# The first pair of rows of a decoder layer taken row by row from the statistics of z on, with a second expert in one-row items and six small constants made later

## The chip, the cores and the metric

One core of one Trainium2 chip runs the whole kernel. The metric is the device time of one execution in microseconds (us). The kernel before took 176.7 us, the median of three runs (176.66, 176.70 and 177.38).

## The reference, cut to what matters

The input is `x`, 4 batch rows of 256 positions by 128 features. Three blocks follow one another, each with a residual and a layer norm:

```python
x = layernorm(x + attn(x))     # gated linear recurrence (HGRN), then a gated MLP
x = layernorm(x + xattn(x, ctx))   # cross attention, 256 keys, padding mask
x = layernorm(x + ffn(x))      # 8 experts, the top 2 weighted by a softmax

def bitlinear(x, w):           # inputs rounded to 8 bits per row, weights to -1, 0, 1
    xn = x * rsqrt(mean(x * x) + eps)
    s = 127 / max(abs(xn))
    return round(xn * s) / s @ ternary(w).T
# attn: i, f, g = bitlinear(rmsnorm(x), w_i / w_f / w_g); h_t = f_t * h_(t-1) + i_t
#       res = bitlinear(rmsnorm(h) * swish(g), w_o) + x
#       gate, y = split(bitlinear(rmsnorm(res), w_gate)); z = swish(gate) * y
#       return res + bitlinear(z, w_down)            # z is 352 wide
# ffn:  h = gelu(x @ W1[e] + b1[e]); out = sum_e weight[e] * (h @ W2[e] + b2[e])
```

The kernel works out all eight experts for every position and weights them with gates that are zero outside the top two.

## The kernel before, in words

The 1024 positions are 8 tiles of 128, two to a batch row. Everything up to z is made in two units of two rows each (`PT` = 4 tiles). From the product with `w_down` on, the work goes by three late parts (`LATE_ROWS` = 1, 1, 2): row 0, row 1, and rows 2 and 3 together. `LATE_STAGES` names the stages that go by these parts; in the kernel before they begin with `down`. So the statistics of z (`z_var`, `z_inv`), the rounding of z (`quant_z`) and its dequantisers are made once for a unit, and a late part takes its share of them.

The expert layer is a list of items, (first tile, end tile, expert). `ITEMS` holds 17: expert 0 for row 0 (item 0), expert 0 for row 1 (item 1), experts 1 to 7 for rows 0 and 1 together (items 2 to 8), and all eight experts for rows 2 and 3 (items 9 to 16). `BY_ROW` = 2 is the number of one-row items. The stage `fc1:n:c` makes chunk c (128 of 512 hidden units) of item n with three f16 products (the weights and x are each split into a high and a low part), `gelu:n:c` takes it through ScalarE into SBUF, `fc2:n:j` makes tile j of the second product, and `combine:n` adds it to the accumulator on VectorE. Items below `SPLIT_FROM` = 5 use plain f32 for the second product; later ones split the hidden values into f16 halves by `high` (ScalarE or VectorE) and `low` (GpSimd or VectorE).

The order of work on every engine is written out by hand in `ORDER`: a list of stages for PE, ACT, DVE and Pool. Each engine goes through its own list in order, and semaphores join them; nothing overtakes. `warm:n` is n idle products that write only to a spare PSUM bank. The lists are what the change rewrites.

The early stages, in the order of the chain: `in_u`, `in_peak`, `in_var`, `in_q` (norm and rounding of x); `means`, `mean_w`, `round`, `turn_w` (mean of a weight, its scale, its rounding to three values, its transpose, by parts 0 to 2); `in_deq`; `if` (products for i and f), `sigmoids`, `swish`, `scan`; `g`, `gain`; `o`, `out_peak`, `out_var`, `out_q`, `res`; `mlp_peak`, `mlp_var`, `mlp_q`; `gate0` to `gate3` (one tile each: two products, Silu or Tanh on ScalarE, a product on VectorE that gives z); `zsq0` to `zsq3` (sum of squares on ScalarE, peak on VectorE); `z_var`, `z_inv`, `quant_z`, `z_q0` to `z_q3` (transposes of the rounded z). The late ones: `down`, `x1`, `scores`, `softmax`, `turn`, `attend`, `ln2`, `x2`, `x2_lo`, `x2_t`, then `router`, `weigh`, `turn_gates` and `bias2`. The lower case names `gram`, `sum_w`, `total_w`, `root_w`, `scale_w`, `whigh` and `wlow` stand for the scaling and splitting of the expert weights, and `key_masks` for the padding mask. A power of a half (the roots and inverse roots of the norms) is worked out on GpSimd.

The function `ternary_scales` (line 945 on) makes the scale of a weight part and, for part 0, six small constants behind it (`half_mean`, `f_gain`, `f_base`, `neg_gain`, `omf_bias`, `omf_scale`, lines 960 to 967). GpSimd makes `u` of the second unit at line 657 and the sum of residual and x at line 678.

Of the kernel before, what the change touches and what calls it, by code (L numbers as in the profile page):

```python
# [152 lines left out]
def made_by(where, n, c):  # L153
# [10 lines left out]
        warm:13 means:0 warm:9 turn_w:0 means:1 warm:17 means:2 warm:5 in_q:0 in_deq:0 turn_w:1 warm:1 if:0 warm:7  # L164
        g:0 warm:4 in_q:1 in_deq:1 warm:1 o:0 if:1 ctx:0 warm:18 ctx:1 turn_w:2 out_q:0 g:1 turn_small warm:1 res:0
        gram:0 vw:0 vw:1 warm:6 sum_w:0 warm:7 mlp_q:0 warm:2 gate0:0 gate1:0 warm:3 gate2:0 gate3:0 gram:1 warm:18
        z_q0:0 z_q1:0 z_q2:0 z_q3:0 sum_w:1 down:0 o:1 down:1 warm:13 x1:0 warm:1 scores:0 warm:5 x1:1 turn:0
        scores:1 attend:0 warm:1 turn:1 warm:2 attend:1 warm:3 out_q:1 x2:0 warm:2 fc1:0:0 fc1:0:1 warm:1 x2:1
        fc1:0:2 res:1 fc1:0:3 fc1:1:0 router:0 fc1:1:1 fc2:0:0 fc1:1:2 fc1:1:3 fc2:0:1 fc1:2:0 fc2:1:0 fc1:2:1
        turn_gates:0 fc1:2:2 fc1:2:3 bias2:0 fc2:1:1 fc1:3:0 fc1:3:1 fc2:2:0 fc2:2:1 mlp_q:1 fc2:2:2 gate0:1 gate1:1  # L170
        fc1:3:2 fc1:3:3 fc2:2:3 gate2:1 fc1:4:0 fc1:4:1 gate3:1 fc2:3:0 fc2:3:1 fc1:4:2 fc1:4:3 fc2:3:2 fc2:3:3
        fc2:4:0 z_q0:1 z_q1:1 z_q2:1 z_q3:1 fc1:5:0 fc1:5:1 down:2 fc1:5:2 fc2:4:1 fc1:5:3 fc1:6:0 fc2:4:2 fc2:4:3
        fc1:6:1 x1:2 fc1:6:2 fc1:6:3 scores:2 fc1:7:0 fc1:7:1 turn:2 fc2:5:0 attend:2 fc2:5:1 fc1:7:2 fc1:7:3
# [1552 lines left out]
```

## Time and profile before

| | |
|---|---|
| median of three runs | 176.7 us (176.66 to 177.38) |
| the profiled execution | 177.44 us, its span 175.6 us |
| granted TensorE clock | 0.996 of full speed |
| TensorE (PE) busy | 160.7 us, 92% of the span |
| ScalarE (ACT) busy | 134.1 us, 76% |
| VectorE (DVE) busy | 132.9 us, 76% |
| GpSimd (POOL) busy | 71.1 us, 40% |

The span runs from the first to the last instruction; 1.84 us of the profiled execution lie outside it. PE's busy time holds the idle products of `warm` too. A row of the timeline below gives the start, the time, the engine, the line, the operation, what it writes and reads, the shape, and in brackets the idle time ahead of it and what ended that. The time of several merged instructions (xN) is from the start of the first to the end of the last. Two instructions behind one another on an engine overlap by some tens of nanoseconds, so what one costs its queue is the step from start to start.

### The profile page before, as it was taken

To read this page: it belongs to the slowest core of one execution; us is meant where nothing else is said; L and a number is where in the kernel's file an instruction comes from. 1 tells how busy PE (TensorE), PEld (TensorE's weight loads), DVE (VectorE), ACT (ScalarE), POOL (GpSimd) and SP (SyncE) were. 2 spreads that over 40 slices of the span, in tenths; PEclk is the share of its full clock that TensorE was granted. 3 is DMA by queue.
4 is the path that set the end of the run, shared out by engine and by line. 5 is a ranking of instruction groups with operands and counts; after the bars stand their busy time and mean duration, and the time that the engine had idled before them with its cause. 6 is when DMAs were issued, how large, how long until landed. Compare 5 with 4: busy or idle time off the path is not lost.

```text
span 175.6 us, 4030 instructions
## 1 busy us (share of the span) xinstructions
PE 160.7 (92%) x1425; PEld 116.3 (66%) x1425; DVE 132.9 (76%) x433; ACT 134.1 (76%) x319; POOL 71.1 (40%) x76
## 2 busy tenths in 40 slices
...
DMA packets 11141, 7.17 MB, mean 41 GB/s; under 512 B 906, under 2 KB 10098, under 8 KB 11122
## 3 DMA queue, kind: packets, MB, share of 16 engines
...
q10 hardware_dynamic: 960, 0.46, 1.0%
...
HBM read 6.40 MB, written 0.52 MB: 39 GB/s over the span
## 4 chain that ended last, share of the span: by engine, by line
PE 68%; DVE 16%; ACT 8%; issue 3%; DMA 3%; POOLq 0%; POOL 0%; DVEq 0%; ACTq 0%
PE Y L1670 8%; PE H L1641 8%; PE H L1646 8%; PE H L1642 8%; PE Y L1672 6%; PE Y L1674 6%; PE Y L1673 6%; ACT junk L763 3%; DMA xt<-in_x 3%; PE Y L1625 2%; PE B L1436 1%; PE A L1551 1%; DVE q_d L1070 1%; PE A L1593 1%; PE A L1538 1%
## 5 line engine op out<-in xcount | busy, mean ns | idle before, releaser
L883 ACT ACTIVATE hid<-H,b_T,w_in_scale 128x512 f32<-128x512 f32 (+1 forms) x64 | 46.9, 759 | 11.3 <-PE H L1646 9.1
L697 POOL TENSOR_TENSOR wide<-hid,h_hi 128x512 f16<-128x512 f32 x35 | 41.6, 1212 | 20.6 <-ACT h_hi L891 13.1
L1672 PE MATMUL Y<-w_hi,h_hi 128*128 128x128 f16 x176 | 30.8, 219 | 0.0
L1673 PE MATMUL Y<-w_lo,h_hi 128*128 128x128 f16 x176 | 30.8, 219 | 0.0
L1674 PE MATMUL Y<-w_hi,wide 128*128 128x128 f16 x176 | 30.8, 219 | 0.0
L1625 PE MATMUL Y<-idle 128*128 128x384 bf16 x140 | 28.2, 342 | 0.0
L1641 PE MATMUL H<-x_hi,w_hi 128*128 128x512 f16 (+1 forms) x64 | 23.9, 373 | 0.1
L1646 PE MATMUL H<-x_lo,w_hi 128*128 128x512 f16 (+1 forms) x64 | 23.8, 372 | 0.0
L1642 PE MATMUL H<-x_hi,w_lo 128*128 128x512 f16 (+1 forms) x64 | 23.8, 372 | 0.0
L1306 DVE TENSOR_TENSOR wide<-hid,h_hi 128x512 f16<-128x512 f32 x13 | 11.2, 865 | 13.0 <-ACT h_hi L891 13.0
L891 ACT ACTIVATE h_hi<-hid 128x512 f16<-128x512 f32 x32 | 18.6, 621 | 2.2 <-PE Y L1674 2.1
L1625 PEld LDWEIGHTS Y<-idle 128*128 128x128 bf16 x140 | 14.4, 106 | 8.8 <-issue 2.4
L1672 PEld LDWEIGHTS Y<-w_hi,h_hi 128*128 128x128 f16 x176 | 17.3, 98 | 2.7
L1673 PEld LDWEIGHTS Y<-w_lo,h_hi 128*128 128x128 f16 x176 | 17.2, 98 | 2.5
L1674 PEld LDWEIGHTS Y<-w_hi,wide 128*128 128x128 f16 x176 | 17.2, 98 | 0.0
L1670 PEld LDWEIGHTS Y<-w_sb,hid 128*128 128x128 f32 x128 | 15.6, 192 | 1.1 <-ACT hid L883 0.2
L1670 PE MATMUL Y<-w_sb,hid 128*128 128x128 f32 x128 | 16.2, 276 | 0.0
L1324 DVE SCALAR_TENSOR_TENSOR acc<-Y,gate_s,acc 128x128 f32<-128x128 f32 x44 | 12.3, 342 | 2.4 <-PE Y L1674 1.8
L1646 PEld LDWEIGHTS H<-x_lo,w_hi 128*128 128x128 f16 x64 | 6.3, 98 | 7.1
L650 POOL TENSOR_TENSOR rstd<-lnv,minus_half 128x2 f32<-128x2 f32 (+1 forms) x6 | 4.9, 818 | 14.6 <-DVE lnv L1088 14.6
L1018 DVE SCALAR_TENSOR_TENSOR w_lo<-w_sb,w_up,w_hi 128x1024 f16<-128x1024 f32 x8 | 10.0, 1281 | 0.0
L1641 PEld LDWEIGHTS H<-x_hi,w_hi 128*128 128x128 f16 x64 | 6.3, 99 | 4.1 <-ACT hid L883 1.2
...
## 6 DMA issues: line engine op xcount, KB each, us to landing
...
```

Of the source, the lines that this page charges most:

```text
L697: v.tensor_tensor(h_lo[:, n % 2, c, 0:cols], hid[:, n % 2, c, 0:cols], h_hi[:, n % 2, c, 0:cols], ALU.subtract).then_inc(h_lo_pool, 1)
L883: a.activation(hid[:, n % 2, c, 0:cols], fc1_bank(n, c)[:, 0:cols], ACT.Gelu, scale=w_in_scale[:, g, 0, l:l + 1], bias=b1_T[:, e * CHUNKS ...
L891: a.activation(h_hi[:, n % 2, c, 0:cols], hid[:, n % 2, c, 0:cols], ACT.Copy).then_inc(h_hi_act, 1)
L1324: v.scalar_tensor_tensor(acc[:, t, :], bank, gate[:, t, e:e + 1], acc[:, t, :], ALU.mult, ALU.add).then_inc(combined, 1)
L1625: t_.matmul(warm, idle[:, 0:P], idle[:, 0:3 * P], start=True, stop=True)
L1641: t_.matmul(bank, w_hi[0][:, e, cols], x_hi, start=True, stop=False)
L1642: t_.matmul(bank, w_lo[0][:, e, cols], x_hi, start=False, stop=False)
L1646: t_.matmul(bank, w_hi[0][:, e, cols], x_lo, start=False, stop=True).then_inc(fc1_done, 1)
L1670: last = t_.matmul(bank, hid[:, n % 2, c, cols], w_sb[1][:, e, rows], start=(c == 0), stop=(c == CHUNKS - 1))
L1672: t_.matmul(bank, h_hi[:, n % 2, c, cols], w_hi[1][:, e, rows], start=(c == 0), stop=False)
L1673: t_.matmul(bank, h_hi[:, n % 2, c, cols], w_lo[1][:, e, rows], start=False, stop=False)
L1674: last = t_.matmul(bank, h_lo[:, n % 2, c, cols], w_hi[1][:, e, rows], start=False, stop=(c == CHUNKS - 1))
```

## The change

Three things are changed, and all four order lists are rewritten.

1. `z_var`, `z_inv` and `quant_z` become late stages: they are made for row 0, for row 1 and for rows 2 and 3. Tile 0 of the first unit gets banks of its own for its gate products; tiles 1 to 3 share one pair, so `gate2` waits for z of tile 1 and `gate3` for z of tile 2. The wait of `x1:0` for all four z transposes goes.
2. `ITEMS` has 18 items: experts 0 and 1 as one-row items (0: row 0, expert 0; 1: row 0, expert 1; 2 and 3: row 1), `BY_ROW` = 4, `SPLIT_FROM` = 6. Two one-row items share a Y bank, and `combine` of the first waits for the second product of both.
3. The six constants leave `ternary_scales` and become a step `gains` of their own on VectorE, two steps later.

No DMA is added, removed or moved.

```diff
-LATE_STAGES = ("down", "x1", ...
+LATE_STAGES = ("z_var", "z_inv", "quant_z", "down", "x1", ...
-SPLIT_FROM = 5
-ITEMS = [(0, 2, 0), (2, 4, 0)] + [(0, 4, e) for e in range(1, EXPERTS)] + [(4, 8, e) for e in range(EXPERTS)]
-BY_ROW = 2
+SPLIT_FROM = 6
+ITEMS = ([(0, 2, 0), (0, 2, 1), (2, 4, 0), (2, 4, 1)] + [(0, 4, e) for e in range(2, EXPERTS)]
+         + [(4, 8, e) for e in range(EXPERTS)])
+BY_ROW = 4
 ...
 ORDER "PE", after (from turn_w:0 to the first combines):
+        warm:13 means:0 warm:1 means:1 warm:8 turn_w:0 warm:1 turn_w:1 warm:9 means:2 warm:4 in_q:0 in_deq:0 ctx:0
 ...
+        res:0 vw:0 vw:1 gram:0 o:1 warm:17 mlp_q:0 sum_w:0 warm:1 gate0:0 gate1:0 warm:6 gate2:0 warm:5 gate3:0
+        gram:1 warm:1 z_q0:0 z_q1:0 warm:1 down:0 warm:1 z_q2:0 warm:1 z_q3:0 warm:6 down:1 x1:0 warm:1 scores:0
+        warm:6 turn:0 sum_w:1 warm:1 x1:1 attend:0 scores:1 warm:9 turn:1 x2:0 warm:1 attend:1 fc1:0:0 fc1:0:1
+        fc1:0:2 out_q:1 fc1:0:3 fc1:1:0 fc1:1:1 res:1 x2:1 fc2:0:0 fc1:1:2 fc1:1:3 fc2:0:1 fc1:2:0 fc1:2:1
+        router:0 fc2:1:0 fc1:2:2 fc1:2:3 fc2:1:1 fc1:3:0 fc2:2:0 fc1:3:1 fc1:3:2 fc2:2:1 fc1:3:3 turn_gates:0
 ...
 ORDER "ACT", after:
+        in_u:0 round:0 round:1 turn_w:0 in_u:1 round:2 turn_w:1 in_q:0 in_deq:0 sigmoids:0 in_q:1 g:0 in_deq:1 ctx:0
 ...
+        zsq0:0 zsq1:0 gate2:0 o:1 gate3:0 zsq2:0 zsq3:0 quant_z:0 z_q0:0 z_q1:0 whigh:0:0 quant_z:1 out_var:1 z_q2:0
+        z_q3:0 whigh:1:0 x1:0 softmax:0 turn:0 x1:1 whigh:0:1 whigh:1:1 softmax:1 turn:1 x2:0 gelu_table gelu:0:0
+        x2_t:0 gelu:0:1 gelu:0:2 out_q:1 gelu:0:3 gelu:1:0 gelu:1:1 x2:1 whigh:0:2 gelu:1:2 gelu:1:3 x2_t:1 gelu:2:0
 ...
 ORDER "DVE", after:
+        in_u:0 means:0 means:1 mean_w:0 in_peak:0 gains mean_w:1 in_var:0 round:0 round:1 means:2 mean_w:2 in_q:0
+        round:2 in_deq:0 in_peak:1 in_var:1 if:0 in_q:1 swish:0 scan:0 gain:0 if:1 o:0 out_peak:0 in_deq:1 out_var:0
+        out_q:0 swish:1 res:0 mlp_peak:0 scan:1 mlp_var:0 vw:0 vw:1 gram:0 mlp_q:0 key_masks total_w:0 gain:1
+        gate0:0 gate1:0 zsq1:0 zsq0:0 z_var:0 gate2:0 zsq2:0 scale_w:0 gate3:0 z_inv:0 zsq3:0 quant_z:0 z_var:1 o:1
+        out_peak:1 z_inv:1 quant_z:1 down:0 gram:1 x1:0 out_var:1 down:1 scores:0 wlow:0:0 x1:1 turn:0 wlow:1:0
+        ln2:0 scores:1 x2:0 out_q:1 x2_lo:0 total_w:1 turn:1 ln2:1 x2:1 scale_w:1 wlow:1:1 x2_lo:1 wlow:0:1 res:1
 ...
-        GATE_BANKS = (((A[0], B[0]), (H[0], H[1])), ((A[1], B[1]), (A[0], B[0])))
+        GATE_BANKS = (((A[0], H[0]), (B[0], H[1]), (B[0], H[1]), (B[0], H[1])), ((A[1], B[1]), (A[0], B[0]), (A[1], B[1]), (A[0], B[0])))
-        FC1_BANKS = ((A[0], H[0]), (B[0], H[1]))
+        FC1_BANKS = ((A[0], Y[1][:].rearrange("p j d -> p (j d)")), (A[0], H[0]), (B[0], H[0]), (B[0], H[0]))
 ...
-                if part == 0:
-                    dve.wait_ge(lb_loaded, 16)
-                    step.mark(v.tensor_scalar(half_mean[:], wmean[:, 0:2], 0.5, None, ALU.mult))
 ...
+            def gains():
+                dve.wait_ge(lb_loaded, 16)
+                step.mark(v.tensor_scalar(half_mean[:], wmean[:, 0:2], 0.5, None, ALU.mult))
 ...
+                elif stage == "quant_z":
+                    dve.wait_ge(inv_ready, k + 1)
+                    for t in range(LATE_TILE0[k], LATE_TILE0[k + 1], 2):
+                        v.tensor_scalar(late_z_tile(q_z, t), late_z_tile(z, t), wholes["inv_z"][:, t:t + 1], ROUND, ALU.mult,
+                                        ALU.add).then_inc(qz_vec, 1)
 ...
-                        dve.wait_ge(fc2_done, n + 1)
+                        dve.wait_ge(fc2_done, n // 2 * 2 + 2 if n < BY_ROW else n + 1)
 ...
                 elif stage == "x1":
-                    if k == 0:
-                        pe.wait_ge(qT_moved["z"], TILE0[1])
                     transpose_late(LATE_B[k], x1[k], x1_ready, k).then_inc(x1T_ready, 1)
```

## Rows read from the trace of the kernel before

**Rows 1.** Windows: the busy time of each engine by stage, then PEclk, DMA share, GB/s

```profile
6.00:33.00 27.00, 23.52 (x164) 15.27 (x163) 22.84 (x87) 20.52 (x83) 6.13 (x6) 1.00 0.70 209
33.00:64.90 31.90, 28.50 (x219) 19.48 (x216) 29.79 (x108) 26.34 (x76) 11.13 (x12) 1.00 0.00 1
69.23:170.20 100.97, 100.35 (x1004) 76.67 (x1002) 74.96 (x221) 82.27 (x152) 48.82 (x42) 1.00 0.02 4
```

**Rows 2.** Timeline, 8.8 to 15 us: DVE, POOL and PE around the first roundings

```profile
8.86 0.15 DVE L967 TENSOR_SCALAR omf_scale<-omf_bias 128x1 f32<-128x1 f32 x1
8.93 1.65 DVE L974 TENSOR_SCALAR wraw<-wraw 128x128 f32<-128x128 f32 x2
...
10.85 0.16 DVE L1048 SCALAR_TENSOR_TENSOR var_in<-ssu_in,tail_in 128x4 f32<-128x4 f32 x1
...
14.77 0.87 DVE L1070 TENSOR_SCALAR q_d<-u,inv_in 128x128 f32<-128x128 f32 x4
...
8.62 0.54 POOL L641 TENSOR_SCALAR gw_half<-norm_w 128x128 f32<-128x128 f32 x1 [5.48 <-DMA norm_w<-in_L_attn_g_norm_w]
9.24 1.26 POOL L657 TENSOR_TENSOR u<-xt,norm_w 128x512 f32<-128x512 f32 x1
...
10.96 2.92 PE L1625 MATMUL Y<-idle 128*128 128x384 bf16 x17
13.72 0.28 PE L1398 MATMUL Y<-wabs,ones 128*128 128x2 f32 x2
```

**Rows 3.** Timeline, 22 to 39 us: DVE from the scan to the MLP, and POOL

```profile
22.30 1.27 DVE L1144 TENSOR_TENSOR_SCAN deq_bc<-wide 128x256 f32<-128x256 f32 x2
...
35.31 0.16 DVE L1048 SCALAR_TENSOR_TENSOR var_mlp<-ssu_mlp,tail_mlp 128x4 f32<-128x4 f32 x1 [0.35 <-ACT junk L763]
35.40 0.69 DVE L982 TENSOR_TENSOR gram<-Y,ident 128x512 f32<-128x512 f32 x1
...
37.32 0.50 DVE L1056 SCALAR_TENSOR_TENSOR step_mlp<-root_mlp,peakq_mlp 128x4 f32<-128x4 f32 x1
...
36.53 1.27 POOL L678 TENSOR_TENSOR xt<-res,xt 128x512 f32<-128x512 f32 x1
```

**Rows 4.** Timeline, 41 to 60 us: DVE from z to the second layer norm

```profile
41.03 0.58 DVE L1196 SCALAR_TENSOR_TENSOR wide<-B,deqg,wide 128x352 f32<-128x352 f32 x1 [0.22 <-ACT wide L824]
...
52.28 0.60 DVE L1093 TENSOR_SCALAR q_d<-u,mv,rstd 128x128 f32<-128x128 f32 x2 [0.17 <-POOL rstd L650]
...
59.57 0.61 DVE L1283 SCALAR_TENSOR_TENSOR u<-A,rsum,q_d 128x128 f32<-128x128 f32 x2 [0.31 <-PE A L1593]
...
62.68 0.60 DVE L1093 TENSOR_SCALAR xt<-u,mv,rstd 128x128 f32<-128x128 f32 x2
```

**Rows 5.** Timeline, 57 to 69 us: PE and ACT at the start of the experts

```profile
57.94 0.60 PE L1576 MATMUL B<-ctx_T,x_T 128*128 128x256 f32 x2
58.37 1.05 PE L1593 MATMUL A<-vw,wide 128*128 128x128 f32 x8
...
64.90 0.27 PE L1641 MATMUL A<-x_hi,w_hi 128*128 128x256 f16 x1 [0.78 <-ACT x_hi L868]
...
67.99 1.06 PE L1538 MATMUL A<-wr_sb,x_T 128*128 128x8 f32 x8
...
69.23 0.94 PE L1670 MATMUL Y<-w_sb,hid 128*128 128x128 f32 x7
...
57.47 0.60 ACT L864 ACTIVATE wide<-H 128x512 f32<-128x512 f32 x1 [0.25 <-PE H L1583]
...
62.50 1.28 ACT L898 ACT_TABLE_LOAD   x1
...
64.38 0.38 ACT L868 ACTIVATE x_hi<-H 128x256 f16<-128x256 f32 x1
```

**Rows 6.** Groups of 65 to 176 us on ACT: busy, mean ns, idle before

```profile
L883 ACT ACTIVATE hid<-H,b_T,w_in_scale 128x512 f32<-128x512 f32 x60 | 44.7, 772 | 10.6 <-PE H L1646 8.6 <-PE Y L1670 1.7
...
L883 ACT ACTIVATE hid<-H,b_T,w_in_scale 128x256 f32<-128x256 f32 x4 | 2.2, 560 | 0.6 <-PE H L1646 0.6
```

More of the change, by code:

```diff
@@ L47 @@
 LATE_TILE0 = tuple(row * TILES for row in LATE_ROW0)
-LATE_STAGES = ("down", "x1", "scores", "softmax", "turn", "attend", "ln2", "x2", "x2_lo", "x2_t")
+LATE_STAGES = ("z_var", "z_inv", "quant_z", "down", "x1", "scores", "softmax", "turn", "attend", "ln2", "x2", "x2_lo", "x2_t")
 ALL_TILES = BATCH * TILES
@@ L163 @@
     "PE": """
[L164 to L173, printed above, removed]
@@ L198 @@
-    "DVE": """
-        in_u:0 means:0 in_peak:0 means:1 mean_w:0 round:0 in_var:0 mean_w:1 means:2 mean_w:2 in_q:0 round:1 round:2
-        in_peak:1 in_var:1 if:0 in_deq:0 in_q:1 swish:0 scan:0 gain:0 if:1 o:0 out_peak:0 in_deq:1 out_var:0 out_q:0
-        key_masks res:0 mlp_peak:0 mlp_var:0 gram:0 vw:0 mlp_q:0 vw:1 total_w:0 swish:1 gate0:0 gate1:0 zsq0:0
-        zsq1:0 gate2:0 gate3:0 scale_w:0 zsq3:0 zsq2:0 z_var:0 gram:1 z_inv:0 quant_z:0 scan:1 gain:1 down:0 o:1
-        x1:0 total_w:1 down:1 out_peak:1 scores:0 x1:1 scale_w:1 wlow:0:0 turn:0 out_var:1 scores:1 ln2:0 turn:1
-        out_q:1 x2:0 ln2:1 x2_lo:0 x2:1 x2_lo:1 res:1 router:0 wlow:1:0 weigh:0 mlp_peak:1 mlp_var:1 scale_gates:0
-        wlow:0:1 bias2:0 combine:0 combine:1 mlp_q:1 wlow:1:1 wlow:0:2 gate0:1 zsq0:1 gate1:1 zsq1:1 gate2:1 gate3:1
-        zsq2:1 zsq3:1 z_var:1 combine:2 z_inv:1 quant_z:1 wlow:1:2 wlow:1:3 wlow:0:3 down:2 combine:3 x1:2 high:5:0
-        high:5:1 combine:4 high:5:2 scores:2 high:5:3 high:6:0 low:5:3 high:6:1 high:6:2 turn:2 ln2:2 high:6:3 x2:2
-        low:6:3 high:7:0 high:7:1 x2_lo:2 combine:5 high:7:2 high:7:3 low:7:3 high:8:0 high:8:1 high:8:2 combine:6
-        router:1 high:8:3 low:8:3 combine:7 weigh:1 low:9:3 combine:8 final:0 low:10:3 final_apply:0 bias2:1
-        scale_gates:1 combine:9 low:11:3 combine:10 low:12:3 combine:11 low:13:3 combine:12 low:14:3 combine:13
-        low:15:3 combine:14 low:16:2 low:16:3 combine:15 combine:16 final_apply:1""",
@@ new lines @@
+        router:0 fc2:1:0 fc1:2:2 fc1:2:3 fc2:1:1 fc1:3:0 fc2:2:0 fc1:3:1 fc1:3:2 fc2:2:1 fc1:3:3 turn_gates:0
+        fc2:3:0 bias2:0 fc1:4:0 mlp_q:1 fc1:4:1 fc1:4:2 gate0:1 gate1:1 fc1:4:3 fc2:3:1 gate2:1 fc1:5:0 gate3:1
+        fc1:5:1 fc2:4:0 fc1:5:2 fc2:4:1 fc2:4:2 fc1:5:3 fc1:6:0 fc2:4:3 fc2:5:0 z_q0:1 z_q1:1 z_q2:1 z_q3:1 fc2:5:1
+        down:2 fc1:6:1 fc2:5:2 fc1:6:2 fc1:6:3 fc2:5:3 fc1:7:0 fc1:7:1 x1:2 fc1:7:2 fc1:7:3 scores:2 fc1:8:0 fc1:8:1
+        turn:2 fc2:6:0 attend:2 fc1:8:2 fc1:8:3 fc2:6:1 fc2:6:2 fc1:9:0 fc1:9:1 fc2:6:3 fc1:9:2 x2:2 fc1:9:3 fc2:7:0
```

191 lines of the change are left out of this document (109 added, 82 removed).

## The prediction

> **What bounds the kernel now.** I read the windows first. From 69.23 to 170.20 us TensorE is busy in 100.35 of 100.97 us, while ScalarE is busy in 82.27 and VectorE in 74.96 [rows 1]. So the last 101 us are TensorE's own work. What the change does there counts only if it adds products, or makes TensorE wait. Ahead of it, from 33.00 to 64.90, VectorE is busy in 29.79 of 31.90 us; TensorE's 28.50 there are largely idle products that fill waits [rows 1]. So the front is a chain through VectorE's list, and a stage comes earlier only if VectorE's list ahead of it gets shorter. The timeline gives the points that join the two: the first expert product at 64.90, after a wait of 0.78 for the high half of x on ScalarE, and the first second product (fc2:0:0) at 69.23 [rows 5]. The end of the kernel is therefore the start of the dense stretch, plus the TensorE work that is still to do there. I follow the new lists from stage to stage and ask how late fc2:0:0 comes, and what TensorE has behind it by then.
>
> **Part 1, the first 30 us (constants made later, lists rewritten).** Before, VectorE clips the first weights at 8.93; the pair takes 1.65 us, because the second clip ends only at about 10.6, just behind POOL's 1.26 us product from 9.24 to 10.50 [rows 2]. In the new list the peak, the constants, the scale of part 1 and `in_var:0` come ahead of these clips. The constants take the same 0.7 us, only elsewhere. The clips would be due at about 9.9, POOL's product still holds them to 10.5, and they and the two clips of part 1, now right behind them, end at 11.1. That is where the sums of part 2 start, 0.3 earlier than before. On TensorE these sums stood behind 17 idle products of 2.76 us (10.96 to 13.72) [rows 2]; now they stand behind turn_w:1 (ScalarE's move ends at about 11.55, the transposes take 0.25) and 9 idle products: 11.8 + 9 x 0.162 = 13.27 instead of 13.72. The rounding of x (14.77) follows it: 0.45 earlier, and with the constants' order and `in_deq` shifted off the path, 0.5 earlier at `out_q:0`.
> This holds if the small operations of `in_var:0` (128x4) run while POOL's product does. The nearest row, a 128x1 operation with an immediate, took 0.15 us inside POOL's operation of 8.62 [rows 2], so I take that. The other bound is the clip beside it: held to 10.5 too, they put everything from here on 0.52 later (the variance is then ready at 10.85, as before, the clips behind it end at 11.3 instead of 11.1, then means:2 at 13.82).
> The key masks (1.3 us) leave the place behind `out_q:0` and `swish:1` (1.1) takes it; both hide under TensorE and ScalarE there.
>
> **Part 2, to the gates.** The scan of unit 1 (two, 1.27 merged, 1.19 as a step [rows 3]) now stands between the MLP's peak and its variance. Before, the variance waited 0.35 for ScalarE and was at 35.31 [rows 3]. The peak now ends 0.5 + 0.1 earlier, at 34.1; + 1.19 for the scan, + 0.2 for two small steps: 35.53. The front's gain is spent, +0.22. Behind it stand vw:0, vw:1 and the gram (0.60 + 0.60 + 0.72 + 0.61 = 2.53 as steps, by 0.69 us for each [rows 3]), longer than the root on POOL. Before, one vw and the gram stood there and the step after them took 0.50, held until POOL's sum ended at 37.80 [rows 3]. New: 35.62 + 2.53 + 0.15 = 38.30 instead of 37.82, +0.48. So z of tile 0 comes at 41.03 + 0.48 = 41.51 [rows 4].
>
> **Part 3, z by rows.** From z of tile 0 to x1 of row 0 VectorE takes 52.28 - 41.03 = 11.25 us now [rows 4]. In the new list the following stands there, as steps: four products 2.0, four peaks 1.7, scale_w 0.5, z_var, z_inv and dequantisers twice 1.1, four waits 0.5 (gate3 among them, which must wait for the shared banks), two roundings of one tile 0.7, `o:1` and its peak 1.35, `down:0` with the norm 1.55, the gram 1.35: 10.75. What left is the scan and the gain; what came is the second set of small steps and the peak. x1:0 is at 52.27, as before. The split of z brings row 0 nothing by itself: row 1's rounding stands on VectorE ahead of `down:0`, and TensorE's `x1:0` stands behind `z_q3` and `down:1`.
>
> **Part 4, attention of row 0.** Scores of row 1 stood ahead of attend:0 on TensorE: ScalarE's move ended at 58.07, the last score product started at 57.94, and `ln2:0` came at 59.57 [rows 4, 5]. Now attend:0 stands first, 0.4 earlier: 59.17. The norm takes 1.45 on VectorE and 0.95 on POOL, and `out_q:1` (1.5) no longer stands ahead of `x2:0`: 61.6 instead of 62.68 [rows 4]. Then softmax:1 and turn:1, whose scores are now later, stand ahead of x2:0 on ScalarE: its high half is at 63.47 instead of 64.38 [rows 5].
>
> **Part 5, the start of the experts.** TensorE has attend:1 (0.9) ahead of fc1:0:0: 63.6 to 64.5, so fc1:0:0 is at 64.5 (before 64.90 [rows 5]). The table load of 1.28 [rows 5] with its idle gelu, which before lay in a gap, now stands between x2:0 and gelu:0:0, which comes at 65.3. TensorE has done fc1:0:0 and 0:1 by 65.1 and waits 0.8 for it at fc1:0:2; later fc1:1:1 waits 0.65 for gelu:0:3, as ScalarE moves out_q:1 in between. With the work between (0.32 a chunk, out_q 0.44, res and x2 0.45) fc2:0:0 is at 68.9, 0.3 before its 69.23. But the router (67.99 to 68.91, 0.92 as a step [rows 5]) was done by then and now is not.
>
> **Part 6, the dense stretch.** Expert 1 for rows 0 and 1 becomes 24 products of 256 columns for 12 of 512: by their steps in the timeline (0.109 and 0.215) +0.04. Second products are as many as before. Eight gelus of 0.56 replace four of 0.77 [rows 6]; as steps (less 0.1 each) 3.7 for 2.8, +0.9 on ScalarE. ScalarE is nearly full around 70 to 80 us but TensorE did not wait for it. Bounds: 0, and 0.5 (my walk through both lists has TensorE wait at fc1:3:3 and fc2:3:0 for gelus behind `mlp_var:1`). Without a row of such a wait I take 0. The last item keeps its form, so the tail behind 170.2 stays.
>
> **Sum.** -0.33 + 0.92 + 0.04 = +0.6 to 0.7 us, against the profiled execution (span 175.6, with 1.84 around it 177.44): 178.1. The median of the runs is 0.7 lower than that execution, so on its scale 176.7 + 0.7 = 177.4 us.
>
> **Rivals.** (a) Slower: POOL's product at 9.24 holds the small steps too. For: the second clip there was held for over a microsecond, and at 37.32 a step of 128x4 took 0.50 and ended with POOL's sum [rows 2, 3]. Against: the 0.15 us row. Price 0.52, from the point where `in_var:0` reaches VectorE before 10.5; nothing on the chain has slack to take it back. 177.4 + 0.5 = 177.9, and 178.4 if the 0.5 of part 6 comes too.
> By the Trainium skill, SBUF — State Buffer, section "Who interferes with whom", a VectorE `tensor_scalar` may use the port pair that it shares with GpSimd, as an operation with two SBUF inputs does, and whoever comes second waits for the other to end. The two held rows agree; by that rule this rival is the case.
> (b) Faster: the head start of row 0 is carried through. If attend:1 and the table load fit into waits, fc1:0:0 follows x2's high half at its old distance (-0.9), and the waits of about 1 us that TensorE has between 64.90 and 69.23 go because row 0's two experts fill them; the work moved behind the start costs 0.5 back: 176.7 - 0.9 - 1.0 + 0.5 = 175.3. For: row 0 now has 8 chunks of its own instead of 4. Against: ScalarE paces them with 0.46 a chunk and three other stages in between.
> (c) The change doesn't do what it says: without the reordering of attention row 0 is no earlier at all, and only parts 2 and 5 count: -0.33 + 1.0 + 0.92 = +1.6, 178.3.
>
> **How the numbers follow.** Forecast 38%, with a range of its own of 176.4 to 178.2; (a) 26%; (b) 27%; (c) 9%. I hold (b) high because a walk by steps of a few hundredths over 60 us can be a microsecond off, and this view overrates chains that join. The measurement tells about 0.5% (0.9 us) from no change. Faster by more: (b), and a little of the forecast's range: 0.29. Slower by more: (a), (c), part of the forecast's: 0.36, rest 0.35. The range leaves out the ends: 175.2 to 178.7.
>
> **What would show it.** Right: fc2:0:0 near 69 with the router behind it; x1:0 near 52.3; PE waits of 0.8 and 0.65 between 65 and 68; clips ending near 10.8 to 11.1. Rival (a): a step of `in_var:0` of over 0.5 us. Rival (b): fc1:0:0 before 64 and no wait behind it. Wrong altogether: z of tile 0 earlier than 41.0, which would mean that the scan was hidden, or new waits of PE in the dense stretch.

## The result and the profile after

The changed kernel takes 179.11 us in the median of four runs (179.02 to 179.29), the kernel before 176.70 (176.66 to 177.38). The ratio is 1.0148, with a 95% interval of 1.012 to 1.0175: slower by 2.4 us. The forecast was 177.4, with a range of 175.2 to 178.7. The sign of its small loss was right, the size was not, and the time lies outside the range.

The profiled execution took 179.02 us, its span is 177.2 us. The windows of the same stages as in [rows 1], and the short one between the first expert product and the first second product:

```profile
6.00:33.00 27.00, 22.68 (x152) 14.86 (x151) 22.41 (x84) 22.36 (x87) 7.69 (x7) 1.00 0.71 209
33.00:64.92 31.92, 27.48 (x216) 18.28 (x215) 29.67 (x106) 22.21 (x69) 9.16 (x11) 1.00 0.01 1
68.54:171.77 103.23, 102.31 (x1024) 78.52 (x1022) 75.81 (x229) 84.65 (x160) 51.90 (x42) 1.00 0.02 4
64.92:68.54 3.62, 3.18 (x30) 2.47 (x28) 2.37 (x13) 3.61 (x9) 1.53 (x2) 1.00 0.00 0
```

The clock is full everywhere. The experts start at 64.92, where they started at 64.90. What is longer is the stretch from the first second product to the end of TensorE: 103.23 us for 100.97, which the earlier start of that stretch (68.54 for 69.23) only partly pays.

The front of the changed kernel, timeline of DVE, POOL and PE, which answers [rows 2]:

```profile
9.32 0.16 DVE L1056 TENSOR_SCALAR tail_in<-ssx_in 128x4 f32<-128x4 f32 x1
9.59 1.03 DVE L1063 SCALAR_TENSOR_TENSOR var_in<-ssu_in,tail_in 128x4 f32<-128x4 f32 x1
10.55 0.62 DVE L994 TENSOR_SCALAR wraw<-wraw 128x128 f32<-128x128 f32 x4
...
9.34 1.26 POOL L674 TENSOR_TENSOR u<-xt,norm_w 128x512 f32<-128x512 f32 x1
10.70 1.09 POOL L663 TENSOR_TENSOR root_in<-var_in,half 128x4 f32<-128x4 f32 x1
...
12.06 1.63 PE L1651 MATMUL Y<-idle 128*128 128x384 bf16 x9
13.53 0.28 PE L1426 MATMUL Y<-wabs,ones 128*128 128x2 f32 x2
```

A step of 128x4, of 0.16 us by its neighbour, took 1.03: it began at 9.59, inside POOL's product, and ended with it. The four clips behind it start at 10.55 and not at 9.7, and TensorE's sums (means:2) are at 13.53 and not at 13.27.

The points of DVE that answer [rows 3] and [rows 4] (variance of the MLP, its step, z of tile 0, x1:0, `ln2:0`, `x2:0`):

```profile
35.93 0.16 DVE L1063 SCALAR_TENSOR_TENSOR var_mlp<-ssu_mlp,tail_mlp 128x4 f32<-128x4 f32 x1
...
38.56 0.15 DVE L1071 SCALAR_TENSOR_TENSOR step_mlp<-root_mlp,peakq_mlp 128x4 f32<-128x4 f32 x1
...
41.92 1.08 DVE L1211 SCALAR_TENSOR_TENSOR wide<-H,deqg,wide 128x352 f32<-128x352 f32 x2
...
52.51 0.59 DVE L1108 TENSOR_SCALAR q_d<-u,mv,rstd 128x128 f32<-128x128 f32 x2
...
59.48 0.61 DVE L1309 SCALAR_TENSOR_TENSOR u<-A,rsum,q_d 128x128 f32<-128x128 f32 x2 [0.57 <-PE A L1619]
...
61.91 0.60 DVE L1108 TENSOR_SCALAR xt<-u,mv,rstd 128x128 f32<-128x128 f32 x2 [0.22 <-POOL rstd L667]
```

ACT and PE at the start of the experts, which answer [rows 5], then the places in the dense stretch where TensorE now stands, and the start of the last item:

```profile
63.77 0.38 ACT L887 ACTIVATE x_hi<-H 128x256 f16<-128x256 f32 x1
64.16 1.28 ACT L917 ACT_TABLE_LOAD   x1
65.56 0.55 ACT L902 ACTIVATE hid<-A,b_T,w_in_scale 128x256 f32<-128x256 f32 x1
...
64.92 0.27 PE L1671 MATMUL A<-x_hi,w_hi 128*128 128x256 f16 x1
...
66.17 0.28 PE L1671 MATMUL A<-x_hi,w_hi 128*128 128x256 f16 x1 [0.43 <-ACT hid L902]
...
68.54 1.06 PE L1702 MATMUL Y<-w_sb,hid 128*128 128x128 f32 x8
...
71.76 0.99 PE L1566 MATMUL A<-wr_sb,x_T 128*128 128x8 f32 x8
...
110.55 1.06 PE L1619 MATMUL B<-vw,wide 128*128 128x128 f32 x8
111.83 0.39 PE L1671 MATMUL H<-x_hi,w_hi 128*128 128x512 f16 x1 [0.23 <-ACT hid L902]
...
168.91 0.22 PE L1704 MATMUL A<-w_hi,h_hi 128*128 128x128 f16 x1 [0.60 <-DVE wide L1332]
```

I use two distances below, since the landing of x moves by half a microsecond from one profile to the next. **Front to experts**: from the rounding of x (`q_d<-u,inv_in` on DVE) to the first expert product. It is 64.90 - 14.77 = 50.13 before and 64.92 - 14.57 = 50.35 after. **Experts to last item**: from the first expert product to the first product of the last item. It is 167.35 - 64.90 = 102.45 before and 168.91 - 64.92 = 103.99 after.

Where the 1.54 of the second distance went, by the starts of TensorE's products, each counted up to the next one's start: up to the first f16 second product (107.75 before, 108.94 after) the expert's first products took 18.34 us for 17.80 (+0.54, waits of the half items included), the transposes of `out_q:1`, which stood ahead of the experts before, +0.47, the f32 second products 14.78 for 14.47 (+0.31), the turn of the gates +0.17, one idle product less -0.17, the turn of the probabilities -0.12 and the router -0.07. Behind it there is the wait at 111.83: the last attention tile takes 1.28 us up to the next product's start, where it took 0.89 before (+0.39). PE of the kernel before:

```profile
109.37 1.06 PE L1593 MATMUL B<-vw,wide 128*128 128x128 f32 x8
110.26 0.22 PE L1672 MATMUL Y<-w_hi,h_hi 128*128 128x128 f16 x1
```

### The profile page after: what moved, and what is told of

It reads as the page before. It is cut to its first block and busy times, and to the rows that moved or that the text cites. A ratio compares the mean times of both kernels' runs of the same rounds, so it can differ in the third digit from the quotient of the medians.

```text
span 177.2 us, 4050 instructions
## 1 busy us (share of the span) xinstructions
PE 160.0 (90%) x1426; PEld 116.0 (65%) x1426; DVE 133.2 (75%) x439; ACT 134.5 (76%) x323; POOL 74.0 (42%) x77
## 5 line engine op out<-in xcount | busy, mean ns | idle before, releaser
L902 ACT ACTIVATE hid<-H,b_T,w_in_scale 128x512 f32<-128x512 f32 (+1 forms) x62 | 45.0, 753 | 11.2 <-PE H L1676 11.0
L715 POOL TENSOR_TENSOR wide<-hid,h_hi 128x512 f16<-128x512 f32 x35 | 43.9, 1275 | 18.3 <-ACT h_hi L910 10.4
L1651 PE MATMUL Y<-idle 128*128 128x384 bf16 x129 | 26.1, 337 | 0.0
L1671 PE MATMUL H<-x_hi,w_hi 128*128 128x512 f16 (+1 forms) x62 | 22.9, 370 | 0.2 <-ACT hid L902 0.2
L1672 PE MATMUL H<-x_hi,w_lo 128*128 128x512 f16 (+1 forms) x62 | 22.9, 369 | 0.0
L1676 PE MATMUL H<-x_lo,w_hi 128*128 128x512 f16 (+1 forms) x62 | 22.9, 369 | 0.0
L1332 DVE TENSOR_TENSOR wide<-hid,h_hi 128x512 f16<-128x512 f32 x13 | 12.2, 945 | 11.6 <-ACT h_hi L910 11.5
L1651 PEld LDWEIGHTS Y<-idle 128*128 128x128 bf16 x129 | 13.4, 105 | 8.0 <-issue 1.7
L1702 PE MATMUL Y<-w_sb,hid 128*128 128x128 f32 x128 | 16.8, 277 | 0.0
L774 ACT ACTIVATE w_hi<-w_sb,w_up 128x1024 f16<-128x1024 f32 x8 | 9.0, 1147 | 0.0
```

The source lines that it names most:

```text
L715: v.tensor_tensor(h_lo[:, n % 2, c, 0:cols], hid[:, n % 2, c, 0:cols], h_hi[:, n % 2, c, 0:cols], ALU.subtract).then_inc(h_lo_pool, 1)
L902: a.activation(hid[:, n % 2, c, 0:cols], fc1_bank(n, c)[:, 0:cols], ACT.Gelu, scale=w_in_scale[:, g, 0, l:l + 1], bias=b1_T[:, e * CHUNKS ...
L1651: t_.matmul(warm, idle[:, 0:P], idle[:, 0:3 * P], start=True, stop=True)
L1671: t_.matmul(bank, w_hi[0][:, e, cols], x_hi, start=True, stop=False)
L1672: t_.matmul(bank, w_lo[0][:, e, cols], x_hi, start=False, stop=False)
L1676: t_.matmul(bank, w_hi[0][:, e, cols], x_lo, start=False, stop=True).then_inc(fc1_done, 1)
```

## The experiments

All ratios are to runs of the kernel before on the same chip, beside them; the medians of these were 176.4 to 176.7 us. The experiments ran on four chips, so small differences between two rows are read from the ratios and the distances. The number of runs is in brackets.

| run | median us (runs) | ratio, 95% interval | front to experts | experts to last item |
|---|---|---|---|---|
| `before_again` | 177.66 (1) | | 50.13 | 102.46 |
| `front_only` | 177.50 (10) | 1.0052, 1.0024 to 1.0081 | 50.14 | 102.43 |
| `front_pool` | 176.48 (10) | 0.9992, 0.9964 to 1.0019 | 50.14 | 102.45 |
| `before_pool` | 176.24 (12) | 0.997, 0.995 to 0.999 | 50.14 | 102.43 |
| `before_quick` | 176.73 (10) | 1.0015, 0.9984 to 1.0046 | 51.09 | 102.44 |
| `best` | 176.79 (12) | 1.0013, 0.9992 to 1.0034 | 50.79 | 102.45 |
| `mix_items` | 178.36 (7) | 1.011, 1.0077 to 1.0142 | 50.13 | 104.16 |
| `items_pool` | 177.88 (6) | 1.0075, 1.0048 to 1.0103 | 50.15 | 104.16 |
| `mix_z` | 180.88 (3) | 1.0243, 1.0192 to 1.0294 | 50.35 | 105.92 |
| `z_pool` | 181.50 (6) | 1.0264, 1.0213 to 1.0314 | 50.34 | 107.45 |
| `after_pool` | 178.19 (6) | 1.0089, 1.006 to 1.0117 | 50.34 | 104.00 |
| `after_attend` | 178.96 (4) | 1.0131, 1.0078 to 1.0184 | 50.35 | 103.59 |
| `after_all` | 177.91 (7) | 1.0068, 1.0044 to 1.0093 | 50.34 | 103.65 |
| `after_quick` | 179.09 (4) | 1.0151, 1.0098 to 1.0205 | 51.01 | 104.02 |

**`before_again`.** No edit.

> The kernel before, unchanged. The profiled execution shown of it ran 0.74 us above the median of its runs, that of the kernel after at its median. Theory: that 0.7 us is how one execution stood to the others and not a property of being profiled, so this profile has a span nearer 174.9 than 175.6, and it shows which stretch the 0.7 us had been in. Rival: every profile of this kernel stands 0.7 above its other runs, and the span is 175.6 again.

The span was 175.9, the execution 177.66 us, beside unprofiled runs of 175.84 to 177.56 with a median of 176.4. So the rival: both profiles of this kernel stand 0.7 to 1.2 us above its median. The distances are the same as in the first profile, so any difference from its other runs should be looked for ahead of the rounding of x.

**`front_only`.** The kernel before with the changed kernel's `gains` and its lists up to `out_q:0`:

```diff
 DVE:
-in_u:0 means:0 in_peak:0 means:1 mean_w:0 round:0 in_var:0 mean_w:1 means:2 ...
+in_u:0 means:0 means:1 mean_w:0 in_peak:0 gains mean_w:1 in_var:0 round:0 round:1 means:2 ...
 PE:
-... turn_w:0 means:1 warm:17 means:2 ...
+... means:0 warm:1 means:1 warm:8 turn_w:0 warm:1 turn_w:1 warm:9 means:2 ...
```

> The kernel before with the changed kernel's order of the first 30 us alone (projection means 1 straight behind means 0, the constants of the scan made later, the turns of the weights earlier), everything from the first output quantiser on as before. Theory (the small steps of the first variance wait for GpSimd's 1.26 us operation, and so the gain at the first output quantiser is nothing): 176.7, between 176.3 and 177.0. Rival (part 1 of the prediction, gain of 0.5 at that quantiser, which reaches the end): 176.2.

Both numbers were wrong: it is 0.9 us slower by the ratio, with an interval of 0.4 to 1.4. Its timeline, DVE, POOL and PE:

```profile
9.85 0.16 DVE L1053 SCALAR_TENSOR_TENSOR var_in<-ssu_in,tail_in 128x4 f32<-128x4 f32 x1
9.93 1.71 DVE L979 TENSOR_SCALAR wraw<-wraw 128x128 f32<-128x128 f32 x4
...
9.97 1.30 POOL L660 TENSOR_TENSOR u<-xt,norm_w 128x512 f32<-128x512 f32 x1
11.23 1.04 POOL L649 TENSOR_TENSOR root_in<-var_in,half 128x4 f32<-128x4 f32 x1
...
13.94 0.28 PE L1405 MATMUL Y<-wabs,ones 128*128 128x2 f32 x2
```

Here POOL's product began later, so the variance passed (0.16) and the clips were held: 1.71 us for four that take 0.62 or 0.84 where no product runs beside them. Sums and rounding of x follow: 13.94 and 14.99, 0.2 later than in [rows 2] (13.72 and 14.77), although x landed 0.2 earlier (5.79 for 6.01).

**`front_pool`, `after_pool`, `before_pool`.** One swap on GpSimd, in `front_only`, in the changed kernel and in the kernel before:

```diff
 Pool:
-in_u:1 in_var:0 in_var:1 ...
+in_var:0 in_u:1 in_var:1 ...
```

> front_only with one more swap: GpSimd takes the root of the first variance ahead of its 1.26 us product of the second pair. In front_only the variance was ready at 10.01 and the root began at 11.23, when that product had ended. Theory (front_only lost its gain there, in GpSimd's queue, and it loses more in runs without the profiler, in which x lands earlier): the root begins by 10.1, the median is 0.5 to 1.0 below front_only's distance to the kernel before, so 176.4 to 176.9 where the kernel before has 176.4. Rival (the gain is lost behind: TensorE's means 2 stands behind nine filler matmuls and starts at 13.5 to 13.9 whatever GpSimd does): the root earlier, the input quantiser within 0.1 of front_only's, no change of the median.

> The changed kernel with one swap: GpSimd takes the root of the first variance ahead of its 1.26 us product of the second pair. Theory (of the 2.4 us, 0.9 are the front: the variance's root stands in GpSimd's queue behind that product; the same swap took 1.0 off front_only): output quantiser, experts and end 0.5 earlier in the profile at the same landing of x, median 0.9 to 1.0 lower: 178.1. Rival (the front was no part of the loss, since the experts of both kernels start at 64.9): the same 179.1.

> The kernel before with the same swap of GpSimd alone. Its profile shows the root waiting for VectorE (0.59), not for the product, so by the profile the swap gives nothing: span and end as before (profiled 177.4 to 177.7). But the unprofiled runs of every kernel with this front are 0.8 to 1.2 below their profiled one, those with the new front are not. Theory A (without the profiler x lands earlier, and GpSimd's product of 10.5 is then the bound here too): median 0.2 to 0.5 below the kernel before. Theory B (the offset has another source): no difference, 176.5.

The swap took 1.0 us off `front_only` (177.50 to 176.48), 0.9 off the changed kernel (179.1 to 178.19) and 0.3% off the kernel before, whose runs it also brings together: 176.03 to 176.49, where the kernel before has 175.81 to 177.65. My mechanism for it was not right, though. In `front_only` the root was ready at 12.27 and its reader ran at 14.60, so it is not the root that waited too long. What the swap changes is the clips: the product now starts behind the root, and by then they are done. DVE, POOL and PE of `before_pool`, then DVE and POOL of `after_pool`:

```profile
8.72 0.52 DVE L977 TENSOR_SCALAR wraw<-wraw 128x128 f32<-128x128 f32 x2
...
9.82 1.04 POOL L649 TENSOR_TENSOR root_in<-var_in,half 128x4 f32<-128x4 f32 x1 [0.74 <-DVE var_in L1051]
10.83 1.27 POOL L660 TENSOR_TENSOR u<-xt,norm_w 128x512 f32<-128x512 f32 x1
...
12.37 0.28 PE L1401 MATMUL Y<-wabs,ones 128*128 128x2 f32 x2
...
9.40 0.84 DVE L995 TENSOR_SCALAR wraw<-wraw 128x128 f32<-128x128 f32 x4
...
8.52 0.54 POOL L659 TENSOR_SCALAR gw_half<-norm_w 128x128 f32<-128x128 f32 x1 [5.38 <-DMA norm_w<-in_L_attn_g_norm_w]
...
10.77 1.27 POOL L675 TENSOR_TENSOR u<-xt,norm_w 128x512 f32<-128x512 f32 x1
```

`after_pool` is the clean case. Right behind `gw_half`, its old place, the product would have begun at about 9.1 (an estimate from 8.52 + 0.54), ahead of the clips at 9.40; it began at 10.77, and the four clips took 0.84. In `before_pool` the pair took 0.52 for the 1.65 of [rows 2], but in that execution the clips began at 8.72 and the old order might have spared them too. In `before_quick`, which has the order of the kernel before up to here and GpSimd's old order, x landed at 5.39 instead of 6.0 to 6.2, and the pair took 0.52 ahead of a product that began at 9.79. In `before_again` it took 1.56 and in `mix_items` 1.66. So in the kernel before the clips meet the product or not, by when x and the norm's weights land.

In the new order they are due 0.7 to 1.5 us later after the landing of x, and in all five profiles with it and GpSimd's old order they or the variance met the product: 1.03 and 1.05 us for the variance in the changed kernel and `mix_z`, 1.71, 1.79 and 1.71 for the four clips in `front_only`, `after_quick` and `after_attend`. That the profiles of the kernel before met it and most of its unprofiled runs did not would explain their 0.7 to 1.2; a later landing of x (6.01 and 6.22, where eleven of the fourteen other profiles have 5.39 to 5.90) is a second source, and the two are not told apart. `mix_items`, whose clips were held, is 0.8 above its median as well, while `before_quick`, whose clips were not, is at its own (176.73 both). The traces can't show the unprofiled runs, so this is argued and not shown.

The swap also answers what the new order is worth by itself. With the swap in both, the old lists take 176.24 and the new ones 176.48, and their intervals overlap: the later constants and the shorter row of idle products gained nothing. From the landing of x to its rounding it is 7.84 in `before_pool` and 8.27 in `front_pool`.

By the Trainium skill, SBUF — State Buffer, section "Who interferes with whom", VectorE and GpSimd share a port pair as an exclusive lock, which a VectorE operation with two SBUF inputs or a `tensor_scalar` in a two-port mode takes; whoever issues first holds it for the whole instruction, while a `tensor_reduce` never contends. The held variance (two SBUF inputs) and the held clips agree, and so does the `TENSOR_REDUCE` of 352 columns: 0.51 us inside GpSimd's product in `before_pool` (10.91), and 0.50 behind its root in the changed kernel (11.95). But not every overlap costs the whole of the other's time. Beside `gw_half` the same variance took 0.24 us in `before_quick`, and ended 0.23 ahead of it:

```profile
9.24 0.24 DVE L1051 SCALAR_TENSOR_TENSOR var_in<-ssu_in,tail_in 128x4 f32<-128x4 f32 x1
...
9.17 0.54 POOL L644 TENSOR_SCALAR gw_half<-norm_w 128x128 f32<-128x128 f32 x1 [6.03 <-DMA norm_w<-in_L_attn_g_norm_w]
```

**`before_quick`, `after_quick`, `best`.** A quicker front in the kernel before, in the changed kernel and in `front_pool`. That of `before_quick`:

```diff
-PE:  warm:17 means:2
+PE:  warm:11 means:2
-ACT: in_u:1 round:2 in_q:0 in_deq:0 turn_w:1
+ACT: in_u:1 in_q:0 in_deq:0 round:2 turn_w:1
-DVE: round:1 round:2 in_peak:1 ... out_var:0 out_q:0
+DVE: round:1 in_peak:1 ... out_var:0 round:2 out_q:0
```

In the other two `round:2` moves in the same way, `turn_w:1 warm:9 means:2` becomes `turn_w:1 warm:3 means:2`, and `turn_w:2` stands behind 16 idle products; in `after_quick` ScalarE's part of `turn_w:2` goes behind `sigmoids:1` too.

> The kernel before with 11 filler matmuls instead of 17 ahead of means 2, ScalarE's rounding of the gate and down weights (1.6 us) behind the moves of the input quantiser's tiles, and their clip on VectorE into its 1.1 us idle ahead of the output quantiser. Theory (the front is a chain through TensorE's fillers and ScalarE's queue, and the experts' start follows it one for one): input quantiser 0.8 to 0.9 earlier, output quantiser about 1.0 earlier, experts and end 0.9 earlier: ratio 0.995. Rival (the chain behind the output quantiser is paced by something else, as the 0.2 lag of the landing of x vanished in front_only): output quantiser earlier, end within 0.3.

> The same edit of the front in the changed kernel: 3 filler matmuls instead of 9 ahead of means 2, the rounding of the gate and down weights behind the moves of the input quantiser's tiles, its clip ahead of the output quantiser, with the turn of these weights behind 16 of the 21 fillers. Theory: output quantiser 0.9 to 1.0 earlier and the end with it, 178.1 where the changed kernel has 179.1 (ratio to the kernel before 1.009). Rival (VectorE is full from 35 to 52 us and takes the gain back, or the experts are held by the second pair's work): output quantiser earlier, end within 0.4 of the changed kernel.

> front_pool (the kernel before with the changed front and GpSimd's swap, 176.48) plus the quick front: 3 fillers instead of 9 ahead of means 2, ScalarE's rounding of the gate and down weights behind the moves of the input quantiser, its clip ahead of the output quantiser. Theory: scan 0.6 to 0.8 earlier than in front_pool, output quantiser 0.3 to 0.6 earlier since the clip beside GpSimd's root costs 0.25, end 176.0. Rival (VectorE's 0.5 us wait ahead of the scan, seen in before_quick and after_quick, comes again and eats it): 176.4.

None gained. The rounding of x came earlier each time (13.09, 13.89 and 13.02), in part by the earlier landing of x, and the distance to the experts grew by 0.65 to 0.96. In `before_quick` the sums waited for the weights instead (0.62 on VectorE for the landing of `w_gate`), so from the landing of x its rounding is 0.14 earlier than in `before_pool`. Five of the twelve runs of `best` also had a lower mean clock (0.982 to 0.984); the other seven have a median of 176.62, no gain either. Two places took what came earlier. The clip beside GpSimd's root cost 0.25 as foreseen. And ahead of the scan VectorE stood for half a microsecond in all three, which it does in no kernel with the old order; in `best`:

```profile
19.79 0.69 DVE L1140 TENSOR_TENSOR wide<-wide 128x512 f32<-128x512 f32 x1
20.98 0.69 DVE L1149 TENSOR_TENSOR_SCAN deq_bc<-wide 128x256 f32<-128x256 f32 x1 [0.50 <-DVE wide L1140]
```

In `before_pool` the same two steps are at 20.18 and 20.96, 0.78 apart and not 1.19. The scan is the 64th operation of VectorE in these three profiles and the 66th in the others; what holds it stays open.

**`mix_items`, `items_pool`.** The kernel before up to the experts, then the changed kernel's items and lists; `items_pool` with GpSimd's swap:

```diff
-ITEMS = [(0, 2, 0), (2, 4, 0)] + [(0, 4, e) for e in range(1, EXPERTS)] + ...
+ITEMS = [(0, 2, 0), (0, 2, 1), (2, 4, 0), (2, 4, 1)] + [(0, 4, e) for e in range(2, EXPERTS)] + ...
```

> The kernel before up to the start of the experts (z of the first pair as a whole), then the changed kernel's items: two experts as one-row items, and its order from there on. Theory (fc2 of item 0 starts 0.7 earlier, then the router 0.9 and 1.2 of small waits of TensorE in the dense stretch come on top): 1.4 above, 178.1, between 177.7 and 178.8. Rival A (all the loss is ahead of the experts): 176.4 to 176.9. Rival B (both only cost together): under 177.5.

> mix_items (the kernel before up to the experts, two experts as one-row items behind) with GpSimd's swap, to be held against before_pool (176.24; 102.43 us from its first fc1 to its last item). Theory (the items alone cost 1.6 to 1.7): 177.9, and 104.1 from the first fc1 to the last item. Rival (the 1.9 of mix_items was partly the front's scatter): 177.2 or less.

The items alone cost 1.71 us from the first expert product to the last item, in both. In the medians it is 1.6 us (177.88 against the 176.24 of `before_pool`), by the ratios 1.9. Their first products took 18.92 us up to the first f16 second product, +1.12. With row 1 not delayed there is no `out_q:1` between them, which may be why they wait longer than in the changed kernel (+0.54). PE in `mix_items`:

```profile
65.61 0.27 PE L1661 MATMUL Y<-x_lo,w_hi 128*128 128x256 f16 x1
66.21 0.28 PE L1656 MATMUL A<-x_hi,w_hi 128*128 128x256 f16 x1 [0.33 <-ACT hid L894]
...
66.94 0.28 PE L1656 MATMUL Y<-x_hi,w_hi 128*128 128x256 f16 x1 [0.23 <-ACT hid L894]
```

A half chunk is 0.33 us for TensorE and 0.45 as a step for ScalarE (0.55 of gelu), so two one-row items in a row go at ScalarE's pace, with the table load ahead of them.

**`mix_z`, `z_pool`.** The changed kernel up to the experts (z by rows), then one expert as one-row items in the old order. `z_pool` has GpSimd's swap and another order of `mix_z`'s first items and of VectorE's work beside them:

```diff
-PE:  fc1:0:0 fc1:0:1 out_q:1 x2:1 fc1:0:2 ...
+PE:  fc1:0:0 out_q:1 fc1:0:1 fc1:0:2 ... fc1:0:3 x2:1
-ACT: x2:0 gelu_table gelu:0:0 x2_t:0 gelu:0:1
+ACT: x2:0 x2_t:0 gelu_table gelu:0:0 out_q:1 gelu:0:1
-DVE: x2:1 scale_w:1 wlow:1:1 x2_lo:1 res:1
+DVE: x2:1 x2_lo:1 res:1 scale_w:1 router:0 wlow:1:1
```

> The changed kernel's code and order up to the start of the experts (front, z of the first pair by rows, scan moved ahead), but the items of the kernel before: one expert as one-row items and the kernel before's order from the first gelu on. Theory (the split of z gives the experts no earlier start, what costs is the second split expert with the work it pushes behind): 176.7 to 177.2. Rival A (the split of z and the longer list of VectorE ahead of the MLP's quantiser cost most of the 2.4 us): 178.5 to 179. Rival B (the two parts only cost together): 177.9.

> The changed kernel up to the experts (z by rows) with GpSimd's swap, one expert as one-row items as before, and the order of mix_z mended in two places. Theory (z by rows brings the first row's experts no earlier and the second row's x2 1.7 us later, and with one expert TensorE has nothing to put there): the first fc1 0.2 later after the input quantiser than in before_pool, and 1.2 to 2.0 us more idle time of TensorE behind it: 177.7 to 178.4. Rival (mix_z's loss was only my order): 176.5, which would make z by rows with one expert the better half of the change.

Worse than I expected, twice. The second row's `x2` reaches TensorE at 67.95 in `mix_z` and 67.96 in `z_pool`, where it was at 66.19 in the kernel before, since row 0 goes ahead of it everywhere; with one expert there are four half chunks to fill the time, and TensorE stands. Windows and PE of `z_pool`:

```profile
66.00:69.10 3.10, 1.60 (x12) 0.90 (x12) 1.09 (x6) 2.86 (x7) 0.70 (x1) 0.99 0.00 0
69.14:72.25 3.11, 3.11 (x15) 2.41 (x15) 3.04 (x13) 0.95 (x2) 1.26 (x1) 0.50 0.01 3
72.25:75.00 2.75, 2.75 (x14) 2.40 (x14) 1.74 (x7) 1.89 (x10) 0.00 (x0) 0.50 0.00 0
...
66.68 0.28 PE L1666 MATMUL A<-x_hi,w_hi 128*128 128x256 f16 x1 [0.87 <-ACT hid L901]
...
69.14 0.37 PE L1666 MATMUL B<-x_hi,w_hi 128*128 128x256 f16 x1 [0.80 <-ACT x_hi L886]
...
69.93 1.88 PE L1565 MATMUL A<-wr_sb,x_T 128*128 128x8 f32 x8
```

TensorE was busy in 1.60 of 3.10 us, and from 69.14 on the granted clock is half of full (1.2 GHz): the router takes 1.88 us for the 1.06 of [rows 5]. Two of its six runs had no such drop (mean clock 0.993 and 0.999) and took 179.8 us, one took 180.9 at a mean clock of 0.982, and three had the mean clock of this profile (0.975) and took 182.1 to 182.3. The profile of `mix_z`, in which TensorE was busy in 2.08 of the same 3.10 us, kept the full clock; a fourth run of it, at a mean clock of 0.973, took 182.9 and is not in its median. So against `before_pool` z by rows without a second expert costs 3.5 us, and 5.9 where the clock falls.

With `items_pool` this gives all four combinations behind GpSimd's swap: neither part 176.24, the items alone 177.88, z by rows alone 179.8 or more, both 178.19. The two parts do not add. The second expert's items keep TensorE at work while row 1 catches up, but even so z by rows gains nothing beside them.

**`after_attend`, `after_all`.** The changed kernel with one edit of TensorE's list; `after_all` has this, GpSimd's swap and a second edit:

```diff
 after_attend, after_all:
-attend:2 fc1:8:2 fc1:8:3 fc2:6:1
+attend:2 fc2:6:1 fc1:8:2 fc1:8:3
 after_all:
-turn_gates:0 fc2:3:0 bias2:0 fc1:4:0
+turn_gates:0 fc1:4:0 bias2:0 fc2:3:0
```

> The changed kernel with one tile of fc2 (0.66 us of TensorE) put between the second pair's attention and the next fc1, where the kernel before has one and the changed kernel waits 0.43 for ScalarE's table and gelu. Theory (the 1.2 us that TensorE lost in the dense stretch are such places in the written order, not work): that wait is gone and the last item starts 0.35 to 0.45 earlier, end 178.7 against 179.1. Rival (the wait only moves to the next fc1, since ScalarE paces there): the same end, with a wait of 0.4 behind.

> after_pool plus two edits of TensorE's written order in the dense stretch: the fc2 tile behind the second pair's attention (0.40 in after_attend), and the first fc1 of item 4 and the second bias ahead of the third item's fc2, so that the four small waits of 0.2 around the turn of the gates go. Theory (what the items cost is mostly such places): 0.4 and 0.4 below after_pool, 177.3. Rival (only the first of them, the others are the handing over between shapes and come back elsewhere): 177.7.

The first edit is worth 0.40 (103.99 to 103.59): where the changed kernel had a wait ahead of fc1, a second product now runs. The medians alone, 0.15 lower here and 0.28 in `after_all`, would not show it. PE of `after_attend`:

```profile
111.17 1.06 PE L1620 MATMUL B<-vw,wide 128*128 128x128 f32 x8
112.07 0.22 PE L1705 MATMUL Y<-w_hi,h_hi 128*128 128x128 f16 x1
```

The second is worth nothing (103.65 in `after_all`): the small waits around the gates came back one place further, as the rival said. The best form of the changed kernel is 177.91, 1.2 us above the kernel before and 1.7 above `before_pool`.

## Why the prediction was wrong, step by step

**Part 1 failed, and with it the scale of the sum.** It took a gain of 0.5 at `out_q:0` because a 128x1 operation had run unheld inside a POOL operation. That row stood beside `gw_half`, and beside `gw_half` the variance itself took only 0.24 (`before_quick`): it said nothing about the product. The row that did was the clip of 1.65 in the same group [rows 2]. The variance was held for 1.03, as rival (a) has it, and the rounding of x gained nothing: it came 8.77 us behind the landing of x, for 8.76 before.

`front_pool` looks as if the rest of part 1 had been right. At the same landing of x as in [rows 2] the rounding came at 14.29 for 14.77 and `out_q:0` at 29.27 for 29.74, the 0.5 of the sum, and it reached the last item in full. But this is luck. That 0.5 is the product out of the way of the clips: held against `before_pool`, where it is out of the way too, the new order gains nothing (176.48 for 176.24).

The other half of the miss is the scale. I worked against a profiled execution 0.7 above the median and took the same 0.7 off the kernel after, whose profile stands at its median (179.02 and 179.11). The 0.7 was no constant. In that execution the clips were held, and in most runs of the kernel before, as argued above, they were not; in the new order they or the variance were held in every profile with GpSimd's old order. So on the medians the front costs 0.9 (`front_only`), where the two profiles side by side show none.

**Parts 2 to 4 held.** To set them against the trace, the forecast's points are set 0.5 later, without the gain of part 1, and the measured points 0.21 later, since x landed at 5.80 in this profile and at 6.01 in that of before (`before_again`, with x at 6.22, has every later point 0.2 later, up to the last item). Then the step of the MLP is 38.77 for 38.80, z of tile 0 42.13 for 42.01, x1:0 52.72 for 52.77, `ln2:0` 59.69 for 59.67, `x2:0` 62.12 for 62.10, the high half 63.98 for 63.97. These are agreements of the points, reached through many small terms that were not measured one by one. That z by rows brings row 0 nothing by itself was right: from the front to the experts it costs 0.21 in every kernel that has it.

**Part 5: the start right, one term the wrong way round.** By the same count the first expert product came at 65.13 for 65.0 and the first gelu at 65.77 for 65.8. The wait at fc1:0:2 was 0.6 between products for 0.8, and the one of 0.65 at fc1:1:1 was absent, so fc2:0:0 came at 68.75 for 69.4. The router behind it was there (71.76), and it is no loss by itself: both kernels have its 0.92 in the stretch from the first expert product on. Its place in the stretch ahead of fc2:0:0 was taken by the transposes of `out_q:1` (0.47) and by waits.

**Part 6 was mis-sized.** It took 0 for new waits in the dense stretch, from bounds of 0 and 0.5. Behind fc2:0:0 my terms give 167.35 - 69.23 = 98.12, + 0.92 + 0.04 = 99.08; measured 168.91 - 68.54 = 100.37, 1.29 more and beyond the upper bound. Part 5's stretch was 0.78 shorter than forecast (3.62 for 4.40), so that between them 0.51 is left. The largest single place is attend:2 with no second product behind it, while ScalarE reloads its table: 0.40, shown by `after_attend`. The f32 second products (0.31) and the turn of the gates (0.17) came on top; the turn stands near the place that I had named (fc1:3:3, fc2:3:0), and moving it did not take its wait away. Most of the other 0.4 stands behind the last product of four first products, where TensorE pauses for 0.1 to 0.2 us (71.20, 78.12, 86.61 and 102.14; the kernel before has one such place, at 75.46). Waits in the dense stretch are what the prediction itself gave as the sign that it is wrong altogether; what ends these four stays open.

In sum, on the profiles: 178.1 was forecast, 179.02 measured. Of the 0.9, 0.5 is part 1, 0.1 the start of the experts and 0.5 parts 5 and 6 together, less 0.2 for the earlier landing of x. On the medians 2.4 for 0.7: 0.9 for the front instead of -0.5, 0.2 for z by rows, 1.5 for the items with the work pushed behind the start. These add up to 2.6, which is what the ratio of 1.0148 gives.

Rival (a) had the mechanism of the front right. With the 0.5 for part 6 it gave 178.4 on the scale of the medians; without the 0.7 that both it and the forecast took off, this is 179.1, for 179.11 measured. That the number comes so close is luck in part, since it holds 0.5 for waits that measured 1.29, and 0.78 too much ahead of fc2:0:0. Rival (b) (175.3) is out: the table load and the two experts at ScalarE's pace left waits, and although `x2:0` came 0.77 earlier (61.91 for 62.68), the first expert product came no earlier (64.92 for 64.90), behind `attend:1`. What it counted on, row 0's own second expert in the waits of row 0, did happen, but only repaired what z by rows had opened. Rival (c) is out: attention was reordered as the lists say, and `x2:0` came earlier.
